# Transposed one-hots of an attention layer: two ScalarE activations in place of one VectorE compare

## The chip, the cores and the metric

The kernel is one program on one NeuronCore of a Trainium2 chip. The metric is device time in microseconds (us), the median of several executions. Engines are named as the profile names them: PE is TensorE's matmuls and PEld its weight loads, DVE is VectorE, ACT is ScalarE, POOL is GpSimd, SP is SyncE, which only issues DMAs here.

## The reference, cut to what matters

Four graph layers run one after the other over 3125 nodes and 53125 edges, which are sorted by receiver (`dst`). The change touches the first, an attention with 4 heads of 64:

```
q_att = jnp.einsum('nhd,rhde->rnhe', q, relation_att)
v_msg = jnp.einsum('nhd,rhde->rnhe', v, relation_msg)
aw_q_edge = q_att[etype, col_idx]
msg_edge = v_msg[etype, row_idx]
attn_score = jnp.sum(aw_q_edge * k[row_idx], axis=-1)
score = attn_score * (relation_pri[etype] / SQRT_DK)
m = jax.ops.segment_max(score, col_idx, num_segments=n)
ex = jnp.exp(score - m[col_idx])
denom = jax.ops.segment_sum(ex, col_idx, num_segments=n)
alpha = ex / denom[col_idx]
agg = jax.ops.segment_sum(alpha[..., None] * msg_edge, col_idx, num_segments=n)
```

The kernel folds the relation matrices into the keys and values of the senders (`kv_table`), so that an edge needs one gathered row of 512 numbers and the query of its receiver.

## The kernel before, in words

`attention` works on slots. A slot is 125 edges whose receivers lie in one tile of 125 nodes; there are 450. Two slots are a pair (225 of them), nine pairs are a batch (25 of them). All engines run through the same order, written out by hand: `by_batches` calls an engine's `body` once for each batch and two times more, and a body has nine steps `p`, one for each pair. `behind(i, h, k, p, lag)` says which pair a step handles: a positive lag is a pair behind the current one, a negative one a pair ahead.

In the step of pair j the engines do this:

- POOL gathers key and value rows from `kv_table` into a ring of 36 slots, two indirect DMAs for a pair. The ring lets it be 18 pairs ahead of the pair that ACT has weighed.
- DVE `multiply` (L1007): keys of pair j times its queries, which stand in PSUM. `total_score` (L1013): sums over each head. `turned_hot` (L996): the transposed one-hots `hot_t` of pair j+2, a compare of the receivers' numbers, which a DMA has spread over the partitions as bf16, with the partition's own number; `hot_t` has three buffers. `one_hots` (L1022): one-hots of pair j-13. `add` (L1041): the sums of pair j-15, from PSUM into the accumulator, one instruction for each slot.
- Between these stand, in steps 0 to 4 of each batch, the pieces of a segmented running maximum of the scores (`softmax_step`), which goes back and forth between DVE and PE, with two exponentials on ACT: L969 in step 2 waits for DVE's L1085, L972 in step 3 for DVE's L1093.
- PE `q_half` (L871): `hot_t` of pair j+1 times the queries. `sum_half` (L882): one-hots of pair j-14 times the weighted messages. Each is two matmuls in the program and four records in the trace.
- ACT `weigh`: eight activations of 64 columns (L952), which scale the values of pair j-13 by the exponentials, and a copy (L955) that signals `weighted`. PE's `sum_half` waits for it, and so does POOL before it overwrites the rows.

Every engine runs ahead until a semaphore stops it, and each handles its own list strictly in order. The code names most small tiles of this stage parts of one tile, `nodes`, and so does the profile.

Of the kernel before, what the change touches and what calls it, by code (L numbers as in the profile page):

```python
# [18 lines left out]
F32 = mybir.dt.float32  # L19
# [4 lines left out]
ALU = mybir.AluOpType  # L24
# [62 lines left out]
def known(t, at_least):  # L87

    return not isinstance(t, int) or t >= at_least
# [91 lines left out]
def constants(nc, c):  # L181

    with nc.sbuf_tensor("iota_i", [128, IOTA], I32) as iota_i, nc.sbuf_tensor("part_i", [128, 1], I32) as part_i:
        made, dve = c.sem("iota_made"), c.sem("const_chain")
        with nc.Block() as block:
            @block.gpsimd
            def _(pool):
                pool.iota(iota_i[:, :], [[1, IOTA]], base=0, channel_multiplier=0).then_inc(made, 1)
                pool.iota(part_i[:, :], [[0, 1]], base=0, channel_multiplier=1).then_inc(made, 1)

            @block.vector
            def _(v):
                do = Chain(v, dve)
                do(v.memset(c.ones[:, :], 1.0))
                v.wait_ge(made, 2)
                do(v.tensor_copy(c.iota[:, :], iota_i[:, :]))
                do(v.tensor_copy(c.part[:, :], part_i[:, :]))
                do(v.tensor_scalar(c.ident[:, :], c.iota[:, 0:128], c.part[:, :], None, ALU.is_equal))
                do(v.tensor_copy(c.ident16[:, :], c.ident[:, :]))

                do(v.tensor_scalar(c.below[:, :], c.iota[:, 0:128], c.part[:, :], None, ALU.is_gt))
# [537 lines left out]
def by_batches(eng, body):  # L739

    for i in range(BATCHES + 2):
        body(i, i % 2, i // 2)


def behind(i, h, k, p, lag):

    d, pp = divmod(p - lag, PAIRS)
    j = PAIRS * i + p - lag
    if isinstance(i, int) and not 0 <= j < SLOTS // 2:
        return None  # L750
    return j, i + d, (h + d) % 2, k + (h + d) // 2, pp
# [13 lines left out]
def attention(nc, c):  # L765
# [7 lines left out]
    with ExitStack() as ctx:  # L773
# [6 lines left out]
        def carve(parts, n):  # L780
# [22 lines left out]
        dl_in = [c.sem(f"dst_rows_in{h}") for h in range(2)]  # L803
        flags_in = [c.sem(f"flags_in{h}") for h in range(2)]
        (let_go, hot_t_ready, q_ready, prod_done, scored, hot_ready, weighted, summed, added, soft, soft_mm, soft_act,
         turned, rows_out, rows_put, clear, soft_seen) = (
            c.sem(n) for n in ("pool_seen_kv", "hot_t_ready", "q_ready", "prod_done", "scored", "hot_ready", "weighted",
                               "summed", "added", "softmax_dve", "softmax_pe", "softmax_act", "flags_turned",
                               "flags_copied", "flags_stored", "acc_clear", "softmax_seen"))
        rows_ps, cols_ps, max_ps, factor_ps = (  # L810
            c.ps[7][0:1, 0:4 * CH], c.ps[7][0:CH, 4 * CH:4 * CH + 2], c.ps[7][0:P, 304:304 + CH], c.ps[7][0:P, 400:400 + HEADS])
        score_ps = c.ps[6][0:CH, 0:P]
# [1 line left out]
        with nc.Block() as block:  # L814
            @block.gpsimd
            def _(pool):
                for s in range(SLOTS):
                    if s >= KVRING and s % 2 == 0:
                        pool.wait_ge(weighted, (s - KVRING) // 2 + 1)
                        pool.sem_inc(let_go, 1)  # L820
                    pool.indirect_dma_start(kv[:, s % KVRING, :], None, c.kv_table,  # L821
                                            bass.IndirectOffsetOnAxis(c.kv_idx[:, s:s + 1], 0))\
                        .then_inc(filled[s % KVRING], 16)
# [117 lines left out]

            @block.scalar
            def _(act):
                def weigh(at):
                    j, b, parity, uses, pp = at
                    if known(j, 3):
                        act.wait_ge(summed, j - 2)
                    if pp == 0:
                        act.wait_ge(soft_act, N_ACT * (b + 1))
                    for side in range(2):  # L950
                        for n in range(HEADS):
                            act.activation(msg[:, pp % 3, side, n * DK:(n + 1) * DK],  # L952
                                           kv[:, parity * BATCH + 2 * pp + side, D + n * DK:D + (n + 1) * DK], ACT.Copy,
                                           scale=ext[:, parity, 2 * pp + side, n:n + 1])
                    act.copy(msg[:, pp % 3, :, D:W], ext[:, parity, 2 * pp:2 * pp + 2, :]).then_inc(weighted, 1)  # L955

                def body(i, h, k):
                    b, parity = i - 1, (h + 1) % 2
                    for p in range(PAIRS):
                        late = behind(i, h, k, p, WEIGH)  # L960
                        if late is not None:
                            weigh(late)
                        if isinstance(i, int) and not 1 <= i <= BATCHES:
                            continue
                        if p == 0:
                            act.copy(ext[:, parity, :, HEADS:EXTRA], some(c.edge_cols, b * BATCH, BATCH)).then_inc(soft_act, 1)
                        if p == 2:
                            act.wait_ge(soft, N_DVE * b + 15)
                            act.activation(kept, drop, ACT.Exp, scale=some(c.no_start, b, 1)).then_inc(soft_act, 1)  # L969
                        if p == 3:  # L970
                            act.wait_ge(soft, N_DVE * b + 18)
                            act.activation(ext[:, parity, :, 0:HEADS].rearrange("p r h -> p h r"),  # L972
                                           gap.rearrange("p (h r) -> p h r", h=HEADS), ACT.Exp).then_inc(soft_act, 1)
                by_batches(act, body)

            @block.vector
            def _(v):
# [8 lines left out]
                v.wait_ge(clear, 3)  # L986
                do = Chain(v, soft)
                pack, place = v.alloc_register("sum_tiles"), v.alloc_register("sum_tile")

                def turned_hot(at):  # L990
                    j, b, parity, uses, pp = at
                    if pp == 0:
                        v.wait_ge(dl_in[parity], 16 * (uses + 1))
                    if known(j, 3):
                        v.wait_ge(q_ready, j - 2)
                    v.tensor_scalar(hot_t[:, pp % 3, :], dl[:, parity, 2 * pp * P:2 * (pp + 1) * P], c.part[0:P, :], None,  # L996
                                    ALU.is_equal).then_inc(hot_t_ready, 1)

                def multiply(at):
                    j, b, parity, uses, pp = at  # L1000
# [101 lines left out]
                def body(i, h, k):  # L1102
                    if known(i, 1):
                        v.load([pack], some(c.sum_tiles, i, 1))
                        bits = v.snap(pack, min_val=0, max_val=(1 << 22) - 1)
                        t = step_to(v, place, bits & 31)
                    for p in range(PAIRS):
                        now, ahead = behind(i, h, k, p, 0), behind(i, h, k, p, -2)
                        weighing, late = behind(i, h, k, p, WEIGH), behind(i, h, k, p, ADD)
                        if now is not None:  # L1110
                            multiply(now)
                        softmax_step(i, h, k, p, 0)
                        if now is not None:
                            total_score(now)
                        softmax_step(i, h, k, p, 1)
                        if ahead is not None:
                            turned_hot(ahead)
                        softmax_step(i, h, k, p, 2)
                        if weighing is not None:
                            one_hots(weighing)  # L1120
                        softmax_step(i, h, k, p, 3)
                        if late is not None:
                            j, b, parity, uses, pp = late
                            for side in range(2):
                                r = 2 * p + side
                                if r:
                                    t = step_to(v, place, t + ((bits >> (4 + r)) & 1))
                                if pp == 0 and side == 0:
                                    rescale(b, t)
                                add(j, parity, pp, side, t)  # L1130
                for j in range(2):
                    turned_hot((j, 0, 0, 0, j))
                by_batches(v, body)
                v.free_register(pack)
                v.free_register(place)
# [1121 lines left out]
def program(nc, c):  # L2257
    outer = ExitStack()
    with outer:
# [8 lines left out]
        c.ps = [c.pair[k // 2][:, k % 2 * 512:(k % 2 + 1) * 512] for k in range(8)]  # L2268
        c.iota = outer.enter_context(nc.sbuf_tensor("iota", [128, IOTA], F32))
        c.part = outer.enter_context(nc.sbuf_tensor("part", [128, 1], F32))  # L2270
        c.ident = outer.enter_context(nc.sbuf_tensor("ident", [128, 128], F32))
        c.ident16 = outer.enter_context(nc.sbuf_tensor("ident16", [128, 128], BF16))
        c.ones = outer.enter_context(nc.sbuf_tensor("ones", [128, 128], F32))
# [144 lines left out]
```

## Time and profile before

| | us |
|---|---|
| median of 3 runs | 6569.28 |
| lowest, highest | 6568.0, 6572.42 |
| the profiled execution | 6608.18 |
| its span, first to last instruction | 6606.4 |
| the attention stage in it | about 1287 to 2186 |

The profiled execution is one run of the program with the profiler on. Its span is what the views of the trace divide up, and times in them count from its start.

### The profile page before, as it was taken

The page shows a single profiled execution, that of the slowest core. Times are in us where ns is not written, and L with a number is a line of the kernel's source. Part 1 is how long each engine was busy: PE and PEld are TensorE (multiplying, and loading weights), DVE is VectorE, ACT ScalarE, POOL GpSimd, SP SyncE. Part 2 cuts the span into 40 slices and gives each one's busy share as a digit, 9 for nine tenths or more (in the row PEclk, how much of TensorE's full clock was granted, in tenths as well). Part 3 has the DMA queues.
Part 4 walks back from the last instruction along what each step waited for, and adds up shares of the span by engine and source line. Part 5 has one row for each costly group of instructions (what it writes and reads, how often), then busy time and mean ns, then how long its engine had stood idle before and what let it go on. Part 6 is the DMA issues. An engine that isn't in the chain of part 4 may idle for free. (4 is left out here: it accounts for less than half of the span.)

```text
span 6606.4 us, 113715 instructions
## 1 busy us (share of the span) xinstructions
PE 4779.7 (72%) x23510; PEld 3520.9 (53%) x23510; DVE 3512.6 (53%) x8354; ACT 1745.5 (26%) x4826; POOL 2315.7 (35%) x1849
## 2 busy tenths in 40 slices
PE   3588799667777758718993498476786777777775
PEld 1233499644444623516882245366675666666664
DVE  4566533389999510142221302666666667666665
ACT  2233211145555100202220001233323333233331
POOL 1000000166665000030003000578827888188870
PEclk9999999879888879959996799789898889888887
DMA  2222333466665023018893131344424444244441
GB/s 97 99 85 87 94 119 117 131 162 155 154 155 146 20 108 126 18 34 252 263 262 109 77 136 46 103 120 118 118 78 115 117 119 119 74 118 119 118 110 58
DMA packets 693948, 768.66 MB, mean 116 GB/s; under 512 B 402774, under 2 KB 559154, under 8 KB 690607
## 3 DMA queue, kind: packets, MB, share of 16 engines
q1 hardware_dynamic: 413805, 469.70, 22.9%
q0 software_dynamic: 276800, 293.32, 17.9%
q10 hardware_dynamic: 3130, 3.20, 0.1%
q8 instruction: 84, 1.38, 0.1%
q14 instruction: 129, 1.06, 0.1%
HBM read 625.48 MB, written 138.39 MB: 116 GB/s over the span
## 5 line engine op out<-in xcount | busy, mean ns | idle before, releaser
L2021 POOL DMA_INDIRECT rel_got<-x_table,tile_src x1275 | 1601.4, 1256 | 1182.1 <-POOLq L2376 536.8
L2083 PE MATMUL banks<-rel_hot,rel_msg 125*128 125x150 f32 x5880 | 1209.2, 335 | 308.2 <-ACT rel_msg L2055 210.0
L2083 PEld LDWEIGHTS banks<-rel_hot,rel_msg 125*128 125x128 f32 x5880 | 970.0, 220 | 401.3 <-DVE acc L2111 301.3
L821 POOL DMA_INDIRECT kv_rows<-kv_table,kv_idx x450 | 545.9, 1213 | 1311.9 <-issue 1116.9
L2055 ACT ACTIVATE rel_msg<-rel_prod 125x256 f32<-125x256 f32 x1470 | 612.1, 417 | 1403.3 <-DVE rel_prod L2124 1376.9
L2111 DVE TENSOR_TENSOR acc<-acc,banks 128x300 f32 x1470 | 685.5, 466 | 248.5 <-PE banks L2083 232.5
L2124 DVE TENSOR_TENSOR rel_prod<-rel_got,banks 125x256 f32<-125x256 f32 x1470 | 610.1, 415 | 369.7 <-issue 183.0
L2068 PE MATMUL banks<-ew_parts,rel_attr 99*125 99x256 bf16 x1470 | 470.2, 320 | 327.1 <-DMA rel_attr<-attr_parts 323.6
L1347 PE MATMUL banks<-sum_adj,nodes 125*128 125x500 f32 (+1 forms) x1400 | 566.4, 565 | 192.6 <-DMA sum_adj<-adj 192.6
L1347 PEld LDWEIGHTS banks<-sum_adj,nodes 125*128 125x128 f32 x1400 | 255.8, 195 | 503.6 <-issue 293.8
L952 ACT ACTIVATE nodes<-kv_rows,nodes 125x64 f32<-125x64 f32 x1800 | 453.5, 334 | 155.1 <-PE banks L882 152.6
L1960 PE MATMUL banks<-hot_cell,hot_low 125*125 125x325 bf16 x1100 | 424.3, 503 | 59.1 <-DVE hot_cell L1981 35.2
L2070 PE MATMUL banks<-ew_parts,rel_attr 96*125 96x256 bf16 x1470 | 450.1, 306 | 0.0
L2068 PEld LDWEIGHTS banks<-ew_parts,rel_attr 99*125 99x125 bf16 x1470 | 228.1, 155 | 409.2 <-DMA rel_attr<-attr_parts 241.7
L871 PE MATMUL banks<-nodes 125*125 (+1 forms) x900 | 305.7, 471 | 115.8 <-DVE nodes L996 99.8
L1960 PEld LDWEIGHTS banks<-hot_cell,hot_low 125*125 125x125 bf16 x1100 | 170.3, 180 | 313.4 <-issue 313.0
L882 PE MATMUL banks<-nodes 125*125 125x264 f32 x900 | 294.9, 457 | 34.1 <-DVE acc L1041 23.3
L871 PEld LDWEIGHTS banks<-nodes 125*125 125x125 f32 x900 | 166.3, 219 | 221.9 <-issue 169.4
L2102 DVE TENSOR_TENSOR rel_hot<-iota,win_key 125x750 f32<-125x750 f32 x294 | 274.4, 934 | 0.1
L1744 POOL DMA_INDIRECT chosen<-expert_table,pos x50 | 61.8, 1236 | 599.8 <-ACTq L1739 584.8
L1718 DVE SCALAR_TENSOR_TENSOR expert_rows<-banks,row_mask,expert_rows 125x256 f32 x113 | 54.7, 484 | 356.9 <-PE banks L1660 356.9
L1513 POOL IOTA row_ids_i<- 125x50 int32 x1 | 0.2, 175 | 682.2 <-SPq L1510 682.2
(383 smaller groups left out, 6911.7 us busy)
## 6 DMA issues: line engine op xcount, KB each, us to landing
w<-in_w SPq DMA_DIRECT2D x226, 512.0 KB
sum_adj<-adj SPq DMA_DIRECT2D x24, 3173.8 KB
rel_attr<-attr_parts SPq DMA_DIRECT2D x1470, 46.9 KB, 2.9
kv_table<-stage SPq DMA_DIRECT2D x25, 2000.0 KB
adj<-adj_stage SPq DMA_DIRECT2D x125, 317.4 KB
rel_got<-x_table,tile_src POOLq DMA_INDIRECT x1275, 4.1
attr_parts<-nodes SPq DMA_DIRECT2D x10, 1992.2 KB
xr<-row_table SPq DMA_DIRECT2D x113, 125.0 KB
```

The lines of the kernel that those rows point to most:

```text
L821: pool.indirect_dma_start(kv[:, s % KVRING, :], None, c.kv_table, bass.IndirectOffsetOnAxis(c.kv_idx[:, s:s + 1], 0))\
L871: mm = pe.matmul(c.ps[buf][0:P, side * D:(side + 1) * D], hot_t[:, pp % 3, side * P:(side + 1) * P], flat(c.nodes_b[:, ds(t, 1), :]), star ...
L952: act.activation(msg[:, pp % 3, side, n * DK:(n + 1) * DK], kv[:, parity * BATCH + 2 * pp + side, D + n * DK:D + (n + 1) * DK], ACT.Copy, ...
L1347: mm = pe.matmul(c.ps[k % 2 * KC + o][:, 0:n * DWIN], x[:, h, o * 128:(o + 1) * 128], adj[:, u % B, 0:n, at:at + DWIN], start=(h == 0), st ...
L1960: mm = pe.matmul(c.banks[0:P, ds((after & (S - 1)) * 1024 + h * 512, DHALF)], hot_low[:, r, 0:P], hot_cell[:, r, h * DHALF:(h + 1) * DHALF ...
L2021: pool.indirect_dma_start(got[:, t % TRING, :], None, table, bass.IndirectOffsetOnAxis(c.tile_src[:, t:t + 1], 0))\
L2055: a.activation(msg[:, r % BUFS, :], prod[:, r % BUFS, :], ACT.Relu).then_inc(msg_ready, 1)
L2068: pe.matmul(c.ps[n % EW][0:P, 0:D], attr[:, n % RING, 0, :], c.ew_parts[:, 0, :], start=True, stop=False)
L2070: pe.matmul(c.ps[n % EW][0:P, 0:D], attr[0:K, n % RING, 1, :], c.ew_parts[0:K, 1, :], start=False, stop=True).then_inc(scaled, 1)
L2083: mm = pe.matmul(c.ps[6 + r % 2][:, k * COLS:(k + 1) * COLS], msg[:, r % BUFS, k * 128:(k + 1) * 128], hot[:, r, :], start=True, stop=True)
L2111: v.tensor_tensor(to, to, c.ps[6 + n % 2][:, 0:KC * COLS].rearrange("p (g n) -> p g n", n=WIN), ALU.add).then_inc(added, 1)
L2124: v.tensor_tensor(prod[:, r % BUFS, :], flat(got[:, ds(k, 1), :]), c.ps[r % EW][0:P, 0:D], ALU.mult).then_inc(prod_done, 1)
```

## The change

`hot_t` for pair j+2 is made by ACT at the head of its step, ahead of `weigh`, in place of DVE. For a receiver number d and a partition number n, the first activation writes abs(d - n), the second relu(1 - that), which is 1 where they are equal and 0 elsewhere, since both are whole numbers. The second waits for the first by a new semaphore, `distance`. A constant `minus_part`, the negative partition number, is made once at the start. The two pairs made ahead of the loop move to ACT too. Nothing else of the order changes.

```diff
+                do(v.tensor_scalar(c.minus_part[:, :], c.part[:, :], -1.0, None, ALU.mult))
...
             @block.scalar
             def _(act):
+                def turned_hot(at):
+                    j, b, parity, uses, pp = at
+                    if pp == 0:
+                        act.wait_ge(dl_in[parity], 16 * (uses + 1))
+                    if known(j, 3):
+                        act.wait_ge(q_ready, j - 2)
+                    act.activation(hot_t[:, pp % 3, :], dl[:, parity, 2 * pp * P:2 * (pp + 1) * P], ACT.Abs,
+                                   bias=c.minus_part[0:P, :]).then_inc(distance, 1)
+                    act.wait_ge(distance, j + 1)
+                    act.activation(hot_t[:, pp % 3, :], hot_t[:, pp % 3, :], ACT.Relu, bias=1.0, scale=-1.0)\
+                        .then_inc(hot_t_ready, 1)
...
                     for p in range(PAIRS):
-                        late = behind(i, h, k, p, WEIGH)
+                        ahead, late = behind(i, h, k, p, -2), behind(i, h, k, p, WEIGH)
+                        if ahead is not None:
+                            turned_hot(ahead)
                         if late is not None:
                             weigh(late)
...
+                for j in range(2):
+                    turned_hot((j, 0, 0, 0, j))
                 by_batches(act, body)
...
-                def turned_hot(at):
-                    j, b, parity, uses, pp = at
-                    if pp == 0:
-                        v.wait_ge(dl_in[parity], 16 * (uses + 1))
-                    if known(j, 3):
-                        v.wait_ge(q_ready, j - 2)
-                    v.tensor_scalar(hot_t[:, pp % 3, :], dl[:, parity, 2 * pp * P:2 * (pp + 1) * P], c.part[0:P, :], None,
-                                    ALU.is_equal).then_inc(hot_t_ready, 1)
...
                         softmax_step(i, h, k, p, 1)
-                        if ahead is not None:
-                            turned_hot(ahead)
                         softmax_step(i, h, k, p, 2)
...
-                for j in range(2):
-                    turned_hot((j, 0, 0, 0, j))
                 by_batches(v, body)
```

Two places show it. The first is VectorE in a plain step in the middle of the stage, before the change. The semaphores that an instruction waits for stand in brackets; the REGISTER_ALU and ISA rows reckon which accumulator tile is meant.

```order
L1007 TENSOR_TENSOR nodes<-kv_rows,banks 125x512 [waits kv_in17,scored,kv_in16,q_ready]
L1013 TENSOR_REDUCE nodes<-nodes 125x2x4 [waits prod_done]
L996 TENSOR_SCALAR nodes<-dst_rows,part 125x250 [waits q_ready]
L1022 TENSOR_TENSOR nodes<-iota,dloc 125x250 [waits summed]
L761 REGISTER_ALU x2
L761 ISA
L1041 ISA [waits added,summed]
L1041 TENSOR_TENSOR acc<-acc,banks 125x264
```

The same step of VectorE with the change, where every line of this stage has a number higher by 8:

```order
L1015 TENSOR_TENSOR nodes<-kv_rows,banks 125x512 [waits kv_in17,scored,kv_in16,q_ready]
L1021 TENSOR_REDUCE nodes<-nodes 125x2x4 [waits prod_done]
L1030 TENSOR_TENSOR nodes<-iota,dloc 125x250 [waits summed]
L762 REGISTER_ALU x2
L762 ISA
L1049 ISA [waits added,summed]
L1049 TENSOR_TENSOR acc<-acc,banks 125x264
```

One instruction has gone, and the rest stands as it stood.

The second place is ScalarE in steps 2 to 4 of a batch, before. L969 and L972 are the two exponentials, L952 and L955 the weighing.

```order
L969 ACTIVATE nodes<-nodes,no_start 1x4 [waits softmax_dve]
L952 ACTIVATE nodes<-kv_rows,nodes 125x64 [waits summed]
L952 ACTIVATE nodes<-kv_rows,nodes 125x64 x7
L955 COPY nodes<-nodes 125x2x8
L972 ACTIVATE nodes<-nodes 125x4x18 [waits softmax_dve]
L952 ACTIVATE nodes<-kv_rows,nodes 125x64 [waits softmax_act,summed]
L952 ACTIVATE nodes<-kv_rows,nodes 125x64 x7
L955 COPY nodes<-nodes 125x2x8
```

The same place of ScalarE with the change; L951 and L954 are new, L984 and L987 are the exponentials, L965 and L968 the weighing:

```order
L984 ACTIVATE nodes<-nodes,no_start 1x4 [waits softmax_dve]
L951 ACTIVATE nodes<-dst_rows,minus_part 125x250 [waits q_ready]
L954 ACTIVATE nodes<-nodes 125x250 [waits dst_distance]
L965 ACTIVATE nodes<-kv_rows,nodes 125x64 [waits summed]
L965 ACTIVATE nodes<-kv_rows,nodes 125x64 x7
L968 COPY nodes<-nodes 125x2x8
L987 ACTIVATE nodes<-nodes 125x4x18 [waits softmax_dve]
L951 ACTIVATE nodes<-dst_rows,minus_part 125x250 [waits q_ready]
L954 ACTIVATE nodes<-nodes 125x250 [waits dst_distance]
L965 ACTIVATE nodes<-kv_rows,nodes 125x64 [waits softmax_act,summed]
```

The one-hots of a step now stand behind the exponential of the step before it, and behind the wait of that exponential for VectorE.

## Rows read from the trace of the kernel before

**Rows 1.** Busy time by stretch: start:end, length, engines with instruction counts, clock, DMA.
```profile
1360.00:2147.00 787.00, 576.69 (x1909) 338.91 (x1907) 716.14 (x1785) 455.58 (x1965) 502.10 (x414) 0.87 0.61 154
2147.00:2186.00 39.00, 25.98 (x74) 16.05 (x74) 28.71 (x79) 27.58 (x122) 0.00 (x0) 0.74 0.00 1
```

**Rows 2.** VectorE's groups, 1360 to 2147: busy us, mean ns, idle before and releaser.
```profile
L1041 DVE TENSOR_TENSOR acc<-acc,banks 125x264 f32 x416 | 177.4, 426 | 38.1 <-DVE acc L1041 2.2 <-issue 0.7 <-PE banks L882 0.4
...
L1007 DVE TENSOR_TENSOR nodes<-kv_rows,banks 125x512 f32<-125x512 f32 x209 | 142.4, 681 | 9.5 <-PE banks L871 8.9
```

**Rows 3.** Waits of that stretch: who waited for whom, us, times, longest.
```profile
POOL kv_rows L821 <- ACT nodes L955: 195.0, 95, 17.9
...
ACT nodes L952 <- PE banks L882: 148.6, 115, 3.3
ACT nodes L969 <- DVE nodes L1085: 144.9, 23, 6.8
```

**Rows 4.** VectorE in order of time, plain steps: start, us, instruction.
```profile
1735.04 0.58 DVE L996 TENSOR_SCALAR nodes<-dst_rows,part 125x250 f32<-125x250 bf16 x1
...
1735.54 0.40 DVE L1022 TENSOR_TENSOR nodes<-iota,dloc 125x250 f32<-125x250 f32 x1
...
1741.90 0.34 DVE L996 TENSOR_SCALAR nodes<-dst_rows,part 125x250 f32<-125x250 bf16 x1
...
1742.15 0.42 DVE L1022 TENSOR_TENSOR nodes<-iota,dloc 125x250 f32<-125x250 f32 x1
```

**Rows 5.** VectorE's L996 and L1022 over the stage: ns, least, median, most.
```profile
L996 DVE TENSOR_SCALAR nodes<-dst_rows,part x225: 340/343/764, 1312.0 to 2144.9; 125x250 f32<-125x250 bf16 x113
...
L1022 DVE TENSOR_TENSOR nodes<-iota,dloc x225: 399/414/422, 1360.1 to 2179.1; 125x250 f32<-125x250 f32 x113
```

**Rows 6.** L996 alone by stretch: VectorE busy us and count.
```profile
1287.00:1360.00 73.00, 6.06 (x16) 0.57 0.82 175
1360.00:2147.00 787.00, 94.22 (x210) 0.87 0.61 154
```

**Rows 7.** The first batch: VectorE waits for gathered rows.
```profile
1330.23 0.69 DVE L1007 TENSOR_TENSOR nodes<-kv_rows,banks 125x512 f32<-125x512 f32 x1 [3.60 <-DMA kv_rows<-kv_table,kv_idx]
```

**Rows 8.** ScalarE in order of time, from one batch's step 3 to the next's step 5.
```profile
1727.81 0.33 ACT L972 ACTIVATE nodes<-nodes 125x72 f32<-125x72 f32 x1 [1.74 <-DVE nodes L1093]
...
1757.87 0.30 ACT L969 ACTIVATE nodes<-nodes,no_start 1x4 f32<-1x4 f32 x1 [6.53 <-DVE nodes L1085]
...
1761.69 0.33 ACT L972 ACTIVATE nodes<-nodes 125x72 f32<-125x72 f32 x1 [1.52 <-DVE nodes L1093]
...
1762.11 2.02 ACT L952 ACTIVATE nodes<-kv_rows,nodes 125x64 f32<-125x64 f32 x8
1764.04 0.19 ACT L955 COPY nodes<-nodes 125x16 f32<-125x16 f32 x1
...
1764.13 2.01 ACT L952 ACTIVATE nodes<-kv_rows,nodes 125x64 f32<-125x64 f32 x8
```

**Rows 9.** ScalarE elsewhere: wide activations, and a copy that waits for the one ahead.
```profile
L2055 ACT ACTIVATE rel_msg<-rel_prod x1470: 416/417/422, 4193.5 to 6439.8; 125x256 f32<-125x256 f32 x184
...
L952 ACT ACTIVATE nodes<-kv_rows,nodes x1800: 331/332/350, 1357.0 to 2182.4; 125x64 f32<-125x64 f32 x180
...
23.89 1.89 ACT L323 CAST nodes<-attr_in 85x2000 bf16<-85x2000 f32 x1 [19.50 <-DMA attr_in<-in_attrT]
25.81 1.88 ACT L325 COPY nodes<-nodes 85x2000 bf16<-85x2000 bf16 x1
```

**Rows 10.** GpSimd's gathers, 1360 to 2147: count, busy us, mean ns, idle and releaser.
```profile
L821 POOL DMA_INDIRECT kv_rows<-kv_table,kv_idx x414 | 502.1, 1213 | 292.7 <-ACT nodes L955 195.0 <-issue 97.7
```

**Rows 11.** A round trip of the running maximum, VectorE and TensorE in order of time.
```profile
1747.67 0.23 DVE L1059 TENSOR_TENSOR nodes<-nodes,valid 125x72 f32<-125x72 f32 x1
1747.94 0.69 DVE L1013 TENSOR_REDUCE nodes<-nodes 125x8 f32<-125x512 f32 x1
1747.96 0.30 PE L893 MATMUL banks<-ident,nodes 125*72 125x125 f32 x1 [1.55 <-DVE nodes L1059]
```

More of the change, by code:

```diff
@@ L805, in attention @@
         (let_go, hot_t_ready, q_ready, prod_done, scored, hot_ready, weighted, summed, added, soft, soft_mm, soft_act,
-         turned, rows_out, rows_put, clear, soft_seen) = (
+         turned, rows_out, rows_put, clear, soft_seen, distance) = (
             c.sem(n) for n in ("pool_seen_kv", "hot_t_ready", "q_ready", "prod_done", "scored", "hot_ready", "weighted",
                                "summed", "added", "softmax_dve", "softmax_pe", "softmax_act", "flags_turned",
-                               "flags_copied", "flags_stored", "acc_clear", "softmax_seen"))
+                               "flags_copied", "flags_stored", "acc_clear", "softmax_seen", "dst_distance"))
         rows_ps, cols_ps, max_ps, factor_ps = (
@@ L1107, in body @@
                     for p in range(PAIRS):
-                        now, ahead = behind(i, h, k, p, 0), behind(i, h, k, p, -2)
+                        now = behind(i, h, k, p, 0)
                         weighing, late = behind(i, h, k, p, WEIGH), behind(i, h, k, p, ADD)
@@ L2270, in program @@
         c.part = outer.enter_context(nc.sbuf_tensor("part", [128, 1], F32))
+        c.minus_part = outer.enter_context(nc.sbuf_tensor("minus_part", [128, 1], F32))
         c.ident = outer.enter_context(nc.sbuf_tensor("ident", [128, 128], F32))
```

## The prediction

> **What bounds the kernel now.** I read the busy shares by stretch first, to see which engine fills the attention stage. In its steady part, 1360 to 2147, DVE is busy 716 of 787 us, PE 577, POOL 502, ACT 456 [rows 1]. That is 91% for DVE. Then I looked at what its remaining 71 us are: 38.1 stand ahead of the accumulator adds and only about 3 of them have another instruction as releaser, and 9.5 stand ahead of the multiplies [rows 2]. These are the register steps at the two adds and at the head of a batch. So DVE hardly ever waits for another engine; it is the pace of the stage. The list of waits says the same from the other side: ACT stood 148.6 us for PE's sums and 144.9 for DVE's L1085, POOL 195.0 for ACT [rows 3]. All three run ahead until a buffer or the running maximum stops them. ScalarE's order of time shows where: its two exponentials come 30.06 us apart from one batch's step 3 to the next one's step 2 (1727.81 and 1757.87), and the wait for L1085 there is 6.53 us [rows 8]. A batch takes 33.88 us (1727.81 to 1761.69), 3.76 a step.
>
> **What goes.** 225 compares L996 leave DVE. What one costs the pace is not its duration but what it adds from start to start, since DVE begins an instruction a little before the last one ends. At 1741.90 it lasts 0.34 and L1022 starts 0.25 later; at 1735.04 it lasts 0.58 and L1022 starts 0.50 later [rows 4]. So 0.083 us are overlap. Over the steady part the compare is busy 94.2 us in 210 instructions [rows 6], 0.449 us each, and 0.449 - 0.083 = 0.366 us of pace each. 210 x 0.366 = **76.9 us**. The 16 ahead of 1360 (6.06 us) I count at nothing: the first batch waits for gathered rows there, 3.60 us at one multiply [rows 7], and a shorter DVE only waits longer. After 2147 there is none. If the whole of both stretches were won, it would be 100.3 us.
>
> The compare lasts 340 ns at least, 343 in the median and 764 at most, while L1022 on the same engine keeps to 399 to 422 [rows 5]. Half of the instructions are thus slowed by something, and the mean of 449 is mostly that. I take it that this goes with the instruction. If instead it fell on the next one, only the undisturbed price would be won: 210 x 0.26 = 55 us.
>
> The Trainium skill names a cause: in the GPSIMD Engine Reference, section Specifications, GpSimd shares its SBUF interfaces with VectorE and contends with VectorE instructions in a two-port mode or with two SBUF inputs. L1022 has two such inputs and so would be a place for the delay to go; by that rule the gain would be the smaller one, and the narrow spread of L1022 beside POOL's gathers speaks against it.
>
> **What comes.** The trace has no Abs of this form, so I bound the pair on ACT. Relu on 256 columns with no operand per partition takes 0.417 us; the weighing with one takes 0.332 for 64 columns [rows 9]. From 256 to 2000 columns 0.417 grows to 1.89, which is 0.84 ns a column. Abs with `minus_part` is then between 0.41 and 0.332 + 186 x 0.00084 = 0.49; the weighing is the nearest row in operands, so I take 0.49. Relu on 250 columns is 0.41, at most 0.49 too. A copy that waits for the one ahead starts 0.03 after its end (23.89 + 1.89 to 25.81) [rows 9]. ACT overlaps neighbours as well: eight weighings and the copy are 8 x 0.332 + 0.19 = 2.85 us of busy time, and take 2.02 from 1762.11 to 1764.13 [rows 8], 0.09 each. The pair costs 0.49 + 0.03 + 0.41 - 0.09 = **0.84 us** (0.76 to 0.92), more than twice what it frees on DVE.
>
> The Trainium skill (ScalarE: Activation LUTs, section What ACT_TABLE_LOAD costs) puts an activation at 186 ns plus 0.833 ns a column and 93 more for an operand per partition, with an overlap of 93: estimated by it, 0.49 and 0.39, and a pair of 0.82. By that rule the sum stays.
>
> **Is it covered on ACT?** What counts is the longest stretch in which ACT must not fall behind. After L972 in step 3 it has eight steps before L969 of the next batch, where DVE releases it. Each is 2.02 + 0.84 = 2.86, eight are 22.9, with L972 (0.33) and the small copy (about 0.2) 23.4 us. The time for them is 30.06 less eight compares (2.9), 27.1 us. So 3.7 us of the wait at L969 are left: ACT's 148.6 us of waiting for PE's sums are used up and most of the 6.5 per batch is not. If that cover were gone, what is late next would be L969, then DVE's `kept1` in step 3 and the next batch's weighing.
>
> The second cover is at the exponentials, since the one-hots now stand behind them. L969 is released in DVE's step 2; the one-hots that follow are for the pair of DVE's step 5, with three steps of some 3.4 us between, and need 0.3 + 0.84. PE uses them one step earlier, still two steps off. The weighing behind them ends 2.0 later, also ahead of PE's sum in step 4. PE meanwhile gets its query matmuls released by `multiply` in place of the compare, which is earlier in the step.
>
> **What else moves.** POOL's gathers are gated by ACT's copy, which now ends later in each step. POOL needs 502.1 + 97.7 = 600 us for the steady part [rows 10], and 710 would be left, so 110 us of slack remain of 187, about 4.7 a batch. PE needs 577 of 710. In the running maximum the compare filled some of DVE's time while PE answered: L893 ends at 1748.26, L1013 at 1748.63 [rows 11], so with the compare gone the answer is still 0.4 us early. One table load moves from ahead of the first batch to step 2 of it, where ACT waits anyway. The constant and the start (two pairs made in 1.7 us, not 0.6) fall ahead of a DMA-paced batch: nothing.
>
> **The sum.** 76.9 us of pace, nothing against it: 6608.2 - 77 = 6531 for the profiled execution. That stands 38.9 above the median of the runs; I take the same 77 off the median: **6492 us**. A batch should shrink from 33.9 to about 30.6.
>
> **Rivals.**
> 1. Part of it stays: the slowing moves to another instruction (55 us won, 6514), or POOL and PE, with less slack, stop DVE now and then. At 1 us a batch that is 24 us, 6516. For it: four engines at 81 to 93% leave little play; ACT's steps come later than before. Against: no wait of DVE for either now.
> 2. ACT becomes the pace. That happens if a pair costs over 0.84 + 3.7/8 = 1.3 us, and all is lost at (30.06 - 0.5)/8 - 2.02 = 1.67 us. Beyond it the kernel is slower: at 2.0 us a batch has 8 x 0.33 = 2.6 us more than now, 25 batches 66 us, 6635. The mechanism is a dependent second activation that costs far more than the 0.03 us of the copy. For it: ACT has two in place of one, in place on the same tile. Against: the copies.
> 3. Nothing changes: the gained time turns into waits for gathered rows. POOL would have to need some 187 us more than it shows. Within 13 us of 6569.
> 4. More is won, up to 100 us, 6469: if the slowing also touches neighbours or the first batch shortens.
>
> **How the numbers follow.** The forecast holds 0.66, rival 1 0.18, rival 2 0.07 (nearly all of it slower), rival 3 0.04, rival 4 0.05. Within 0.2% (13 us) of the median is about what a measurement of this kernel can't tell from no change. Faster: 0.66 + 0.18 + 0.05 less 0.02 of rival 1 is 0.87. Same 0.06, slower 0.07. The range takes in the full 100 us below and, above, a gain of only 39 us (55 with another 16 lost in waits): 6469 to 6530. That leaves out rivals 2 and 3 and the worst of 1.
>
> **What would show it.** In the profile after: DVE busy about 94 us less in the stage and its share near 88 to 90%; the batch at about 30.6 us; ACT's two new groups near 490 and 410 ns, its busy time in the stage up by some 200 us; its wait for L1085 shrunk to 3 or 4 us a batch and its wait for PE's sums nearly gone; POOL's wait for ACT down by some 77. The prediction is wrong if DVE waits at L1007 for PE's L871, if L1022 gets longer, or if ACT has no idle time ahead of L984.

## The result, and the profile after

| | before | after |
|---|---|---|
| median of 4 runs, us | 6568.64 | 6506.67 |
| lowest to highest | 6560.67 to 6572.42 | 6505.62 to 6509.99 |
| span of the profiled execution | 6606.4 | 6505.6 |

The medians lie 62 us apart. The ratio to the kernel before is 0.9903, with a 95% interval of 0.989 to 0.9915, which is a gain between 56 and 72 us, against the 77 forecast. A later set on one chip gave 0.990 (0.9885 to 0.9915) for the same kernel.

The two profiled executions differ by 101 us, more than the medians, because the one of before was a long one (38.9 us above its median). So I compare inside the attention stage, between events that both traces have: first gather (L821, now L822), first weighing and last weighing (L952, now L965). I call the way from the first gather to the first weighing the head, and from there to the last weighing the steady part.

| us | first gather | first weighing | last weighing | head | steady |
|---|---|---|---|---|---|
| before | 1287.7 | 1357.0 | 2182.4 | 69.3 | 825.4 |
| after | 1289.5 | 1361.9 | 2114.3 | 72.4 | 752.4 |

The steady part is 73.0 us shorter and the head 3.1 longer, 70 together. That lies in the interval of the medians; what is left between 62 and 70 can't be told from their spread.

Busy time of the steady stretch after, columns as in [rows 1] (PE, PEld, DVE, ACT, POOL, granted clock, DMA):

```profile
1364.00:2080.00 716.00, 537.01 (x1910) 351.20 (x1910) 643.11 (x1577) 608.11 (x2382) 504.78 (x414) 0.88 0.66 169
```

DVE is busy 643 of 716 us, 90%, and still the pace; ACT has gone from 456 of 787 to 608 of 716, 85%. VectorE's main groups in that stretch, the counterpart of [rows 2]:

```profile
L1049 DVE TENSOR_TENSOR acc<-acc,banks 125x264 f32 x416 | 177.7, 427 | 38.4 <-DVE acc L1049 1.6 <-issue 1.3 <-PE banks L883 0.4
...
L1015 DVE TENSOR_TENSOR nodes<-kv_rows,banks 125x512 f32<-125x512 f32 x210 | 143.2, 682 | 10.9 <-issue 8.2 <-DMA kv_rows<-kv_table,kv_idx 1.4 <-PE banks L872 0.6
L1030 DVE TENSOR_TENSOR nodes<-iota,dloc 125x250 f32<-125x250 f32 x210 | 87.0, 414 | 3.2
```

The idle times ahead of the adds and the multiplies are what they were, 38.4 and 10.9 us against 38.1 and 9.5. No wait has taken the place of the compare. The two new groups on ScalarE over the stage:

```profile
L951 ACT ACTIVATE nodes<-dst_rows,minus_part x225: 486/499/507, 1312.7 to 2074.4; 125x250 f32<-125x250 bf16 x113
...
L954 ACT ACTIVATE nodes<-nodes x225: 411/412/414, 1313.3 to 2074.9; 125x250 f32<-125x250 f32 x113
```

And ScalarE in order of time from a batch's step 2 into step 5, against [rows 8]:

```profile
1695.84 0.30 ACT L984 ACTIVATE nodes<-nodes,no_start 1x4 f32<-1x4 f32 x1 [3.81 <-DVE nodes L1093]
1696.04 0.49 ACT L951 ACTIVATE nodes<-dst_rows,minus_part 125x250 f32<-125x250 bf16 x1
1696.56 0.41 ACT L954 ACTIVATE nodes<-nodes 125x250 f32<-125x250 f32 x1
1696.87 2.00 ACT L965 ACTIVATE nodes<-kv_rows,nodes 125x64 f32<-125x64 f32 x8
...
1699.74 0.33 ACT L987 ACTIVATE nodes<-nodes 125x72 f32<-125x72 f32 x1 [0.77 <-DVE nodes L1101]
...
1702.76 0.50 ACT L951 ACTIVATE nodes<-dst_rows,minus_part 125x250 f32<-125x250 bf16 x1
1703.29 0.41 ACT L954 ACTIVATE nodes<-nodes 125x250 f32<-125x250 f32 x1
1703.61 2.00 ACT L965 ACTIVATE nodes<-kv_rows,nodes 125x64 f32<-125x64 f32 x8
...
1705.61 0.50 ACT L951 ACTIVATE nodes<-dst_rows,minus_part 125x250 f32<-125x250 bf16 x1
...
1726.91 0.30 ACT L984 ACTIVATE nodes<-nodes,no_start 1x4 f32<-1x4 f32 x1 [3.94 <-DVE nodes L1093]
```

The pair takes 0.85 us from start to start (1702.76 to 1703.61) and a whole step 2.85 (to 1705.61). After the exponential of step 3 ScalarE runs eight steps without a gap, and then still waits 3.94 us for VectorE. This batch takes 31.07 us (1695.84 to 1726.91), where 30.6 were forecast. The waits of the stretch, against [rows 3]:

```profile
POOL kv_rows L822 <- ACT nodes L968: 111.4, 77, 21.0
ACT nodes L984 <- DVE nodes L1093: 90.5, 23, 4.4
```

### The profile page after: what moved, and what is told of

The parts are those of the page before. It is cut to its first block and busy times, and to the rows that moved or that the text cites. A ratio compares the mean times of both kernels' runs of the same rounds, so it can differ in the third digit from the quotient of the medians.

```text
span 6505.6 us, 113941 instructions
## 1 busy us (share of the span) xinstructions
PE 4731.9 (73%) x23510; PEld 3536.7 (54%) x23510; DVE 3435.2 (53%) x8130; ACT 1911.4 (29%) x5276; POOL 2310.1 (36%) x1849
## 3 DMA queue, kind: packets, MB, share of 16 engines
q1 hardware_dynamic: 413805, 469.70, 22.6%
## 5 line engine op out<-in xcount | busy, mean ns | idle before, releaser
L822 POOL DMA_INDIRECT kv_rows<-kv_table,kv_idx x450 | 548.5, 1219 | 1241.1 <-issue 1129.7
L965 ACT ACTIVATE nodes<-kv_rows,nodes 125x64 f32<-125x64 f32 x1800 | 450.8, 332 | 2.4 <-PE banks L883 2.3
L883 PEld LDWEIGHTS banks<-nodes 125*125 125x125 f32 x900 | 170.8, 209 | 148.4 <-issue 109.5
L872 PEld LDWEIGHTS banks<-nodes 125*125 125x125 f32 x900 | 182.9, 223 | 113.5 <-issue 59.9
```

The source lines that it names most:

```text
L872: mm = pe.matmul(c.ps[buf][0:P, side * D:(side + 1) * D], hot_t[:, pp % 3, side * P:(side + 1) * P], flat(c.nodes_b[:, ds(t, 1), :]), star ...
L883: mm = pe.matmul(c.ps[2 + 2 * ((b + pp) % 2) + side][0:P, 0:W], hot[:, pp % 3, side, :], msg[:, pp % 3, side, :], start=True, stop=True)
L965: act.activation(msg[:, pp % 3, side, n * DK:(n + 1) * DK], kv[:, parity * BATCH + 2 * pp + side, D + n * DK:D + (n + 1) * DK], ACT.Copy, ...
```

## The experiments

Head and steady part are measured in each trace as in the table above. Where a chip differs, the ratio to the kernel before on that chip counts.

| kernel | ratio to before, 95% | head, us | steady, us | DVE's small copy (1x4), mean ns |
|---|---|---|---|---|
| before | 1 | 69.3 | 825.4 | 159 |
| after | 0.9903 (0.989 to 0.9915) | 72.4 | 752.4 | 259 |
| e1 compare put back, idle | 1.0014 (1.0005 to 1.0023) | 73.5 | 828.9 | 369 |
| e2 before, no gathers | 0.9952 (0.9939 to 0.9966) | 70.7 | 798.3 | 159 |
| e3 after, no gathers | 0.9876 (0.9861 to 0.9891) | 73.2 | 742.0 | 159 |
| e4 750 more columns on ACT | 0.9956 (0.9942 to 0.9969) | 72.3 | 791.9 | 232 |
| e5 compare with two inputs | 0.9997 (0.9988 to 1.0006) | 71.3 | 822.9 | 441 |
| e6 250 more columns on ACT | 0.9911 (0.9896 to 0.9926) | 72.9 | 755.5 | 159 |
| e7 three more one-hots on ACT | 0.9885 (0.987 to 0.99) | 72.4 | 751.3 | 346 |
| e8 after again | 0.99 (0.9885 to 0.9915) | 72.3 | 753.1 | 270 |
| e9 rows held back | 0.9894 (0.9878 to 0.9911) | 70.0 | 752.4 | 282 |
| e10 three others on ACT | 0.9876 (0.986 to 0.9893) | 73.1 | 737.3 | 378 |
| e11 two on ACT | 0.9875 (0.9859 to 0.9892) | 70.7 | 749.4 | 282 |
| e12 e10 and e9 | 0.9861 (0.9845 to 0.9878) | 74.5 | 734.4 | 365 |

**e1: does the gain come from VectorE's time?**

```diff
+                        if behind(i, h, k, p, -2) is not None:
+                            v.tensor_scalar(cmp_out, cmp_in[:, :], c.part[0:P, :], None, ALU.is_equal)
                         softmax_step(i, h, k, p, 2)
```

> The changed kernel, with a compare put back on VectorE at the old place: same form and size (250 bf16 columns in, f32 out), but from a constant tile into a tile that nobody reads. ScalarE still makes the one-hots. Theory A (VectorE's start-to-start times are the pace, ScalarE's two activations are covered by its idle time ahead of the exponential): the whole gain goes again, 6569 us, within 8 either way, and a mean compare near 449 ns. Rival B (the gain comes from TensorE getting its query matmuls released earlier, not from VectorE's time): it stays near 6507. Anything between tells how the 62 us divide.

Ratio 1.0014: the whole gain goes, and 9 us more. The steady part is 828.9, 76.5 above the changed kernel. Theory B is out: with ScalarE making the one-hots as in the changed kernel, and TensorE's matmuls released by them, nothing is left. ScalarE's 0.85 us a pair cost nothing there that the trace shows: between first and last weighing VectorE stands idle for 79.9 us in e1 and for 80.1 in the kernel before. The steady part is 3.5 us longer than before because VectorE is busy for 3.6 us more, in the small instructions below. The mean of the compare was 417 ns, not 449; in its place the first-edge compare (L1106, 310 ns before) and the 4-column copy of the running maximum (L1082, 159 before) grew:

```profile
L1128 DVE TENSOR_SCALAR cmp_out<-cmp_in,part 125x250 f32<-125x250 bf16 x223 | 92.9, 417 | 0.0
L1106 DVE TENSOR_SCALAR nodes<-iota,dloc 1x125 f32<-1x125 f32 x25 | 13.6, 542 | 0.0
...
L1082 DVE COPY nodes<-nodes 1x4 f32<-1x4 f32 x25 | 9.2, 369 | 0.9
```

**e2 and e3: what slows the compare?** The same edit, in the kernel before and in the changed one. Both kernels leave out every gather after the first 36 slots, and VectorE's wait for it:

```diff
-                for s in range(SLOTS):
+                for s in range(KVRING):
...
-                    for side in range(2):
+                    for side in range(2 if j < KVRING // 2 else 0):
                         v.wait_ge(filled[parity * BATCH + 2 * pp + side], 16 * (uses + 1))
```

> The kernel before, with GpSimd's gathers after the first 36 slots left out: VectorE and ScalarE work on the rows of the first two batches again and again, so the numbers are not those of the reference. What it shows is VectorE without GpSimd beside it. Theory A1 (the compare is slowed by GpSimd's gathers): L996 is 340 to 345 ns in all 225 instances, and the stage is some 22 us shorter from it, more where other small VectorE instructions were slowed too. Rival A2 (the slow compares have another cause, such as neighbours on VectorE): its mean stays near 449 ns.

> The changed kernel with the same gathers left out (same remark on its numbers). Theory A1: the distance to the kernel before without gathers is only the undisturbed price of the compare, 225 x 0.26 = 58 us or a little less, against 73 in the steady part with gathers; VectorE's small instructions (the 4-column copy and add of the running maximum, which became longer with the change) go back to about 160 ns. Rival A2: the distance stays at 73 or more.

Without the gathers of GpSimd the compare takes 347 ns in the mean, against 449 with them [rows 5, 6], and the copy of the changed kernel is back at 159 ns in all 25 instances. This is VectorE's compare in e2 and then the copy in e3:

```profile
L996 DVE TENSOR_SCALAR nodes<-dst_rows,part 125x250 f32<-125x250 bf16 x225 | 77.9, 347 | 15.0 <-DMA dst_rows<-dst_rows_dram 15.0
```

```profile
L1079 DVE COPY nodes<-nodes x25: 158/159/160, 1354.2 to 2078.6; 1x4 f32<-1x4 f32 x25
```

So the gathers are the cause. They are two things, GpSimd's instruction of 1.21 us and the data that it sets moving, and the two traces with gathers tell which of them it is. These are two gathers of the kernel before; the compares beside them, at 1735.04 and 1741.90, are in [rows 4]:

```profile
1734.31 1.22 POOL L821 DMA_INDIRECT kv_rows<-kv_table,kv_idx  x1 [0.31 <-issue]
...
1741.90 1.21 POOL L821 DMA_INDIRECT kv_rows<-kv_table,kv_idx  x1 [0.30 <-issue]
```

The compare that starts with a gather, at 1741.90, takes 0.34 us. The one that starts 0.73 us into a gather takes 0.58 and ends at 1735.62, 0.09 behind the gather's end at 1735.53. The whole stage is like this: 103 of the 225 compares are longer than 356 ns, and 102 of these end 86 to 92 ns after the end of a gather's instruction. They began between 0.54 and 0.93 us after the gather's start; those that began up to 0.46 us after it, or 0.95 us or more, are not lengthened. The copy in the changed kernel does the same:

```profile
1689.66 1.21 POOL L822 DMA_INDIRECT kv_rows<-kv_table,kv_idx  x1 [0.30 <-issue]
1690.48 0.35 DVE L1079 COPY nodes<-nodes 1x4 f32<-1x4 f32 x1
```

It is longer than 174 ns in 18 of 25 instances, and 17 of them end 33 to 35 ns before a gather's end. So the delay lasts until GpSimd's instruction ends, whatever its data does, and it falls on whichever of these two instructions is under way late in it.

The gathers cost the kernel before 27.1 us of its steady part (825.4 - 798.3) and the changed one 10.4 (752.4 - 742.0). Between e2 and e3 lie 56.3 us, which is the undisturbed price of the compares (58 expected). Of the 10.4, 4.7 are busy time of VectorE and 5.7 idle time. The 73.0 us divide into 56.3 and 16.7 us of delay by gathers that went with the compare.

**e5: does the slowing belong to the form?**

```diff
-                    v.tensor_scalar(hot_t[:, pp % 3, :], dl[:, parity, 2 * pp * P:2 * (pp + 1) * P], c.part[0:P, :], None,
-                                    ALU.is_equal).then_inc(hot_t_ready, 1)
+                    v.tensor_tensor(hot_t[:, pp % 3, :], dl[:, parity, 2 * pp * P:2 * (pp + 1) * P],
+                                    c.part[0:P, :].to_broadcast([P, 2 * P]), ALU.is_equal).then_inc(hot_t_ready, 1)
```

> The kernel before, with its compare on VectorE written as an operation on two tensors: the partition's number is spread over 250 columns as the second input, where before it was an operand for each partition. Theory A3 (GpSimd's gathers slow the one-input forms between SBUF tiles, and L1022, a compare of two tensors, keeps to 399 to 422 ns beside them): the compare takes 413 ns in nearly all instances, 0.33 from start to start against 0.366, so about 8 us are won, 6566. Rival: the two-input form is slowed as well once it stands at this place, or the delay goes to the small one-input instructions of the running maximum: no gain, and their mean rises.

The compare itself came out as expected, 409 ns. But the copy of four numbers in one partition went from 159 to a mean of 441 ns, 7 us in all, and the steady part is only 2.5 us shorter; the ratio can't be told from 1. The rival was right. VectorE's groups in e5:

```profile
L996 DVE TENSOR_TENSOR nodes<-dst_rows,part 125x250 f32<-125x250 bf16 x225 | 91.9, 409 | 14.9 <-DMA dst_rows<-dst_rows_dram 14.9
...
L1071 DVE COPY nodes<-nodes 1x4 f32<-1x4 f32 x25 | 11.0, 441 | 0.9
```

The compare with two inputs is not held at the place where the one with one input was. This one starts 0.77 us into a gather:

```profile
1733.11 1.21 POOL L821 DMA_INDIRECT kv_rows<-kv_table,kv_idx  x1 [1.37 <-ACT nodes L955]
1733.88 0.41 DVE L996 TENSOR_TENSOR nodes<-dst_rows,part 125x250 f32<-125x250 bf16 x1
```

**e6 and e4: how much play has ScalarE?** 2 x 125 and 6 x 125 columns:

```diff
                         .then_inc(hot_t_ready, 1)
+                    act.activation(spare, c.iota[0:P, 0:1].to_broadcast([P, 2 * P]), ACT.Relu)
```

> The changed kernel with one more activation of 250 columns of a constant in each step of ScalarE, 0.32 us from start to start. Eight of them are 2.6 us of the 3.9 that ScalarE waits ahead of the first exponential. Theory A: covered, so the time is that of the changed kernel within 5 us, and that wait falls to about 1.3 us a batch. Rival (what VectorE waits for when ScalarE is late, the gathered rows that ScalarE lets go, comes before the wait is used up): 10 us or more are lost already here.

> The changed kernel with one more activation in each step of ScalarE, 750 columns of a constant into a tile that nobody reads, about 0.82 us long and 0.73 from start to start. ScalarE had 90.5 us of waiting ahead of the first exponential in the steady part, 3.9 a batch, for the eight steps from one exponential to the next. Theory A: 8 x 0.73 = 5.8 us are 1.9 more than that, so a batch is about 1.9 us longer, 24 batches 46 us: about 6553, ScalarE's wait for VectorE ahead of the exponential is gone, and VectorE now waits for TensorE or ScalarE. Rival C (ScalarE has more play than that since its lead of two steps can be used up too): the loss is well under 46 us. Rival D (each step of ScalarE counts): 225 x 0.73 = 164 us, 6670.

e6 is 0.9911, not to be told from the 0.990 of the changed kernel beside it, and its steady part is 755.5, 2.4 us above that. So 2.6 us a batch are covered; ScalarE's wait ahead of the exponential fell to 1.7 us a batch (39.1 in 23), where 1.3 were expected. In e6 the 1x4 copy was not slowed at all, but the two copies of 72 columns were, from 187 ns to 292 and 290: the delay had moved once more. e4 lost 39.5 us in the steady part, 1.6 a batch, where 1.9 or 46 were expected. The point where ScalarE's play ends is where it was put, within 0.3 us a batch. The exponential then waits 6.3 us in all, and what VectorE waits for is this (L1017 is its multiply):

```profile
L1017 DVE TENSOR_TENSOR nodes<-kv_rows,banks 125x512 f32<-125x512 f32 x225 | 153.5, 682 | 79.2 <-DMA kv_rows<-kv_table,kv_idx 48.4 <-issue 26.2 <-PE banks L873 3.7
```

It waits for gathered rows, 48.4 us against 22.6 in the changed kernel. Between first and last weighing this wait is 29.2 against 1.4 us, most of the 34.5 by which VectorE's idle time grew: ScalarE lets the ring's rows go later, and the gathers come late. The prediction had named `kept1` and the next weighing as what would be late next; it is the gathers.

**e7, e10, e11: can ScalarE take more?** The other one-hots of some pairs, with pp in a set, made by two Abs of 125 columns and one Relu of 250; PE waits for their own semaphore:

```diff
+                    if pp in ON_ACT:
+                        for side in range(2):
+                            act.activation(hot[:, pp % 3, side, :], c.iota[0:P, 0:P], ACT.Abs, scale=-1.0,
+                                           bias=c.dloc[:, 2 * j + side:2 * j + side + 1]).then_inc(near, 1)
+                        act.wait_ge(near, 2 * on_act(j + 1))
+                        act.activation(hot[:, pp % 3], hot[:, pp % 3], ACT.Relu, bias=1.0, scale=-1.0)\
+                            .then_inc(hot_by_act, 1)
...
-                        if weighing is not None:
+                        if weighing is not None and weighing[4] not in ON_ACT:
```

e7 has the set (1, 4, 7), e10 (1, 3, 4), e11 (1, 4).

> The changed kernel with more of the same: in three of nine steps the other one-hots (L1022 of before) are also made by ScalarE, by two Abs of 125 columns and one Relu of 250, about 0.93 us. VectorE loses three times 0.33 us from start to start a batch, 25 us in all; ScalarE's 2.8 us a batch are under the 3.9 of its wait. Theory A: 25 us faster than the changed kernel. Rival (the play is used up before, as a wait of VectorE for rows or of TensorE for the one-hots): less than 10 us.

> The other one-hots of three steps of nine on ScalarE as before, but in steps 5, 7 and 8 in place of 5, 8 and 2: in the last trial the add of step 2 waited 0.52 us for TensorE, whose pace is the slower one there, so that what VectorE gave up in step 2 came back as a wait (10.9 us in all). Theory: three times 0.33 us a batch are now won nearly whole, about 20 us below the changed kernel. Rival (ScalarE's later copies make gathers late, and VectorE waits for rows): under 10 us below it.

> Only steps 5 and 8: two times 0.33 us a batch, 16 us below the changed kernel by the theory, with 1 us more of ScalarE's play left. If rows come late only with three, this one is as fast as that with three or faster.

e7's steady part is 1.8 us below that of e8 on the same chip, not 25; its ratio is 10 us lower, with intervals that overlap. VectorE did less between first and last weighing (648.6 us busy, against 670.5 in e8), but stood idle for 20.1 us more. The largest part, 12.5 us, stands ahead of the adds of step 2, where the one-hots had filled a wait that is there anyway; the waits for gathered rows and for TensorE's queries each grew by some 6 us:

```profile
1696.12 0.48 DVE L1112 TENSOR_TENSOR_SCAN nodes<-nodes 72x125 f32<-72x125 f32 x1
1697.12 1.00 DVE L1063 TENSOR_TENSOR acc<-acc,banks 125x264 f32 x2 [0.52 <-DVE nodes L1112]
```

e10 takes step 7 instead of step 2. Its steady part is 737.3, 15.8 below e8, of 20 expected, and its ratio of 0.9876 lies 16 us below e8's, with intervals that overlap by 0.0008; e9, the changed kernel with another load held back and on e10's chip, has 752.4. e11 should have won 16 and won 3.7 in the steady part, though its ratio equals e10's. Its trace divides the shortfall: VectorE was busy 11.0 us less than in e8, not 16, since its small copies were slowed (282 and 325 ns, where 159 and 187 are the least), and it stood idle 7.4 us more, for rows and for TensorE's queries. Between 1364 and 2080 these two waits are 1.7 and 0.6 us in e8, and in e11:

```profile
DVE nodes L1029 <- DMA kv_rows<-kv_table,kv_idx: 7.0, 4, 2.7
DVE nodes L1029 <- PE banks L876: 5.8, 16, 0.7
```

The granted clock between 1400 and 2050 was 0.87 in e11, 0.88 in e8 and 0.92 in e10. What part of the waits for TensorE in e11, and of e10's gain, is the clock's stays open.

What is left of ScalarE's wait ahead of the exponential tells why it ends there:

```profile
L998 ACT ACTIVATE nodes<-nodes,no_start 1x4 f32<-1x4 f32 x22 | 6.5, 297 | 3.2 <-DVE nodes L1107 3.2
```

In e10 it is 3.2 us in 22 batches, in e11 it is 35.1 in 21, which is 1.7 a batch. A pair moved seems to take from this wait twice: once by what it adds on ScalarE (0.93) and once by what it saves on VectorE (0.33), since the wait is the difference of the two. Three pairs are then 3.8 us of the 3.9, and two leave 1.4, near the 1.7 of e11. I had counted only 2.8 for three.

**e9 and e12: the head.** SyncE holds the load of the receivers' rows:

```diff
                         sp.wait_ge(hot_t_ready, PAIRS * (i - 1))
+                        sp.wait_ge(scored, PAIRS * (i - 1) - 2)
```

> The changed kernel, with SyncE holding the load of the next receivers' rows (562 KB) until VectorE has also scored the seventh pair of the batch, which is when the kernel before let it go. In the kernel before this load left at 1331.9 in the first batch, in the changed one at 1323.7, while gathers were late. Theory E: that load, let go earlier by ScalarE's lead, delays the gathers for the first running maximum; held back, the way from the first gather to the first weighing shortens from 72.3 to 73.5 us (all runs with ScalarE's one-hots) to 69.3 to 71.3 (all with VectorE's), 2 us, which the median hardly shows: 6505 to 6512. Rival: it stays at 72 or more, and the head's loss comes from ScalarE's own list.

> Steps 5, 7 and 8 on ScalarE and the receivers' rows held back as well: the sum of both, 2 us below the one with three steps alone.

The load moved as meant, to 1332.8 from 1323.7. The head was 70.0 us in e9 but 74.5 in e12, with the same hold, and 70.7 in e11 without it. So the theory has no support. Nor is it sure that the head is longer with ScalarE's one-hots at all: without the hold it was 70.7 to 73.5 in nine traces, against 69.3 to 71.3 in three with VectorE's. VectorE's waits in the head are for gathers that come late, by up to 7.9 us for one in the changed kernel and 10.4 in e3. What moves them stays open; it is worth 2 or 3 us.

e12 is the fastest kernel of the study, 0.9861 of the kernel before (0.9845 to 0.9878); on its chip that is 6491.7 us against 6583.3. It beats both kernels, the changed one by some 25 us. Its interval overlaps e10's, so the hold is not shown to have a part in it.

## Why the prediction was right, and where it was off

**The pace.** Right: VectorE's start-to-start times set the stage, and e1 shows it from the other side. The steady part shrank by 73.0 us of 76.9.

**The price of the compare.** 0.366 us each was the mis-sized term. It holds two parts, and the forecast did not separate them, though the trace of before has what is needed (the ends of the slow compares beside those of the gathers): 0.26 undisturbed, which e2 and e3 confirm (56.3 us for 55 by the same rows), and the slowing by GpSimd, 22 us, of which 16.7 were won. The forecast took it that the slowing belongs to the instruction. It belongs to whichever one-input instruction is under way late in a gather: the 1x4 copy grew from 159 to 259 ns in the changed kernel, and L1105 (L1097 before) from 175 to 215 ns, 3.5 us together. Rival 1 named this with a size of 22 us; some 5 of them stayed. It was luck that no more did: the instructions that were left at such moments are few (25 of a kind, where the compares were 225), and the forecast had not asked which they are. The head, which the forecast had at nothing, came out 3.1 us longer, so 70 of 77 are seen in the trace.

The Trainium skill (GPSIMD Engine Reference, section Specifications) says that GpSimd contends with VectorE in two-port modes or with two SBUF inputs. For the compare the trace agrees that there is contention, 449 ns with gathers beside it and 347 without; which mode it ran in no trace shows. For two inputs no run here shows it: L1022 has a mean of 416 ns in e2, without gathers, and 413 with them, and the compare with two inputs of e5 has 409.

**The pair on ScalarE.** 0.49 + 0.03 + 0.41 - 0.09 = 0.84 us; measured 0.85, with 499 and 412 ns in the median.

**The cover.** 3.7 us a batch were to be left of the wait ahead of the first exponential; 90.5 us in 23 batches are 3.9. ScalarE's wait for TensorE's sums is gone (2.3 us in all, forecast nearly none). The limit that follows from it held in e4 and e6. POOL's wait for ScalarE fell by 84 us where 77 were named.

**Two smaller misses.** The forecast said that DVE's busy time would fall by about 94 us. It fell by 73 (716 to 643): busy time counts an overlap once, so it falls by the start-to-start price too. And of what would be late next it named the wrong thing, as e4 showed.

**The range.** 6506.7 lies inside 6469 to 6530, 15 us above the forecast.

## What to carry to other kernels

Price an instruction that leaves the pacing engine by what it adds from start to start, and ask how much of that is delay from another engine: such delay may stay behind and settle on another instruction. Whether it does can be read from the trace of before, by setting the ends of the slow instances beside the ends of the other engine's instructions. Work given to an engine that waits once a period is free up to that wait, but the wait shrinks by what the work adds there and by what it saves here, so count both. Look at which buffers the loaded engine lets go: late rows, not its own results, were the first thing missed when the play was gone.

## What the runs showed of the hardware

A copy of four numbers in one partition on VectorE takes 158 to 160 ns in every instance without GpSimd's gathers, and up to 586 ns with them when its neighbours change. This row of e5 shows least, median and most:

```profile
L1071 DVE COPY nodes<-nodes x25: 159/490/586, 1352.6 to 2157.2; 1x4 f32<-1x4 f32 x25
```

In the kernel before, the same copy, at the same place, was never slowed. The slow instances end at a fixed distance from the end of a gather's instruction: 86 to 92 ns behind it for the compare of 250 columns in the kernel before, 32 to 34 ns ahead of it for this copy in e5, 4 to 6 ns ahead for the copies of 72 columns in e6 (13 of 14 slow ones). The compare with two inputs, L1022, keeps to 399 to 422 ns beside the same gathers [rows 5]. Which instruction pays for a gather depends on how the two engines' lists happen to meet. The granted clock of TensorE changes in these traces between two levels, 1.2 and 2.4 GHz. Its mean between 1400 and 2050 was 0.88 of the higher one in the kernel before and in the changed one, 0.92 and 0.91 in e10 and e12, and 0.87 in e11.
